# Windowed top-32 attention layer on one core: where the weights' exponential is taken, the width of the denominators' products, and the engine that finishes the last 256 tokens

### What does this kernel compute?

```
h = layernorm(x) * (1 + ca) + sa                 # x: 2 x 2048 x 128
q = relu(h @ enc_q);  v = relu(h @ enc_v)        # 8 heads of 16
for each head, each token t:
    dist = sqrt(sum((q[t-j] - q[t])^2 * metric) + 1e-8),  j = 0..63, causal
    topd, top_idx = the 32 nearest of the window
    infl = exp(-topd);  infl /= infl.sum() + 1e-8
    context = infl @ v[top_idx] + gate * 0.1 * (q_unit @ U @ V)
    out = q * context
x = x + ga * (out @ decoder)
h = layernorm(x) * (1 + cb) + sb
x = x + gb * (real(ifft(fft(h) @ w)) + bias)
```

### What does the change do?

`U` is now Relu(R / TAKEN - 2^-30), with `R` = TAKEN = -2^100 where a key is taken: 1 for what is taken, 0 for the rest. ScalarE takes exp(-Y) in place as soon as the root is there (`decay`), and GpSimd multiplies it by `U` into the frame `W`. The denominators' products run over all four streams at once: 8 products of 256 columns in place of 32 of 64. For the last round, VectorE alone adds 1e-8, takes the reciprocal, scales, adds `G` and multiplies by the query, reading both products from PSUM, between its bodies 15 and 16. The diff below is cut: of ScalarE's body it shows the second and third group (the first and fourth are changed alike), and the last round's removal from ScalarE's and GpSimd's parts is left out.

```diff
-LEFT_OUT = 1024.0
+LEFT_OUT = -2.0 ** -30
...
-            def exponent(n, u):
+            def weigh(n, u):
 
                 if known(n, GROUPS):
+                    need(pool, decay_ready, n + 1)
                     need(pool, left_out_ready, n + 1)
-                    g.tensor_tensor(Y[:, u % 2], Y[:, u % 2], U[:, u % 2], ALU.add).then_inc(exponent_ready, 1)
+                    need(pool, wt_ready, n - 3)
+                    w = W[:, u * GB:(u + 1) * GB]
+                    frame = bass.AP(tensor=w.tensor, offset=w.offset + u * GQ,
+                                    ap=[list(w.ap[0]), [P + QB, GB], [1, SPAN]])
+                    g.tensor_tensor(frame, Y[:, u % 2], U[:, u % 2], ALU.mult).then_inc(weights_ready, 1)
...
-                    a.activation(Y[:, u % 2], Y[:, u % 2], ACT.Exp, scale=0.5)
+                    a.activation(Y[:, u % 2], Y[:, u % 2], ACT.Exp, scale=0.5).then_inc(dist_ready, 1)
...
                     a.activation(U[:, u % 2], R[:, u % 2], ACT.Relu, bias=eps[:, 3:4],
-                                 scale=LEFT_OUT / -OUTSIDE).then_inc(left_out_ready, 1)
-
-            def weigh(n, u):
+                                 scale=1.0 / TAKEN).then_inc(left_out_ready, 1)
+
+            def decay(n, u):
 
                 if known(n, GROUPS):
-                    need(act, exponent_ready, n + 1)
...
-                    a.activation(frame, Y[:, u % 2], ACT.Exp, scale=-1.0).then_inc(weights_ready, 1)
+                    need(act, dist_ready, n + 1)
+                    a.activation(Y[:, u % 2], Y[:, u % 2], ACT.Exp, scale=-1.0).then_inc(decay_ready, 1)
...
                 distance(n + 1, 1)
+                decay(n + 1, 1)
 
                 left_out(n + 1, 1)
                 modulate(i - 2)
-                weigh(n + 1, 1)
                 scores(n + 3, 3)
                 weights_t(n + 1, 1, i)
                 result(i - 2)
                 ln_distance(n + 2, 2)
                 values(i)
                 distance(n + 2, 2)
+                decay(n + 2, 2)
 
                 left_out(n + 2, 2)
                 residual(i - 1)
                 inverse_norm(i)
-                weigh(n + 2, 2)
...
+            def last_product():
+
+                dve.wait_ge(context_ready, SUPERS)
+                dve.wait_ge(o_ready, LAST)
+                dve.wait_ge(heb_ready, SUPERS)
+                then(v.tensor_scalar(DEN[:], pD, 1e-8, None, ALU.add))
+                then(v.reciprocal(RD[:], DEN[:]))
+                then(v.tensor_tensor(CR[:], pC, RD[:], ALU.mult))
+                then(v.tensor_tensor(CG[:], CR[:], G[:], ALU.add))
+                need(dve, att_ready, LAST)
+                v.tensor_tensor(O[:].rearrange("p (s t) -> p s t", s=NS), CG[:].rearrange("p (s t) -> p s t", s=NS),
+                                streams(Q, column(LAST), SQ), ALU.mult).then_inc(last_o_ready, 1)
...
-                    for s in range(NS):
-                        for e in range(2):
-                            for h in range(4):
-                                t.matmul(pD[h * PQ:(h + 1) * PQ, s * SQ:(s + 1) * SQ], ones[:, e, :],
-                                                WT[:, :, s, :, 2 * h + e], start=(e == 0), stop=(e == 1))
+                    for e in range(2):
+                        for h in range(4):
+                            own = WT[:, :, :, :, 2 * h + e]
+                            taken = bass.AP(tensor=own.tensor, offset=own.offset,
+                                            ap=[list(own.ap[0]), [QB * NH, NS], [P, SLOTS], [NH, QB]])
+                            t.matmul(pD[h * PQ:(h + 1) * PQ], ones[:, e, :], taken, start=(e == 0), stop=(e == 1))
```

More of the change, by code:

```diff
@@ L225, in build @@
         left_out_ready = sem("left_out_ready")
-        exponent_ready = sem("exponent_ready")
+        dist_ready = sem("dist_ready")
+        decay_ready = sem("decay_ready")
         weights_ready = sem("weights_ready")
@@ L250, in build @@
         o_ready = sem("o_ready")
+        last_o_ready = sem("last_o_ready")
         att_ready = sem("att_ready")
@@ L264, in build @@
         LAG = 2
+        LAST = SUPERS - 1
         def need(eng, s, value):
@@ L350, in distance @@
                                     S[:, u % 2], ALU.subtract).then_inc(dist2_ready, 1)
-            def exponent(n, u):
+            def weigh(n, u):
                 if known(n, GROUPS):
+                    need(pool, decay_ready, n + 1)
                     need(pool, left_out_ready, n + 1)
-                    g.tensor_tensor(Y[:, u % 2], Y[:, u % 2], U[:, u % 2], ALU.add).then_inc(exponent_ready, 1)
+                    need(pool, wt_ready, n - 3)
[3 more added lines that the diff above has]
+                    g.tensor_tensor(frame, Y[:, u % 2], U[:, u % 2], ALU.mult).then_inc(weights_ready, 1)
             def refined(k):
-                if known(k, SUPERS):
+                if known(k, LAST):
                     need(pool, den_ready, k + 1)
@@ L417, in body @@
                 n = NU * i
-                exponent(n - 1, 3)
+                weigh(n - 1, 3)
                 distance(n, 0)
@@ L423, in body @@
                         squares(w)
-                exponent(n, 0)
+                weigh(n, 0)
                 distance(n + 1, 1)
@@ L427, in body @@
                 refined(i - 1)
-                exponent(n + 1, 1)
+                weigh(n + 1, 1)
                 scaled(i - 1)
@@ L433, in body @@
                 ahead(i, 2)
-                exponent(n + 2, 2)
+                weigh(n + 2, 2)
                 distance(n + 3, 3)
@@ L643, in body @@
                 left_out(n - 1, 3)
-                weigh(n - 1, 3)
                 scores(n + 1, 1)
@@ L649, in body @@
                 distance(n, 0)
+                decay(n, 0)
                 left_out(n, 0)
-                weigh(n, 0)
                 denominator(i - 1)
@@ L681, in body @@
                 distance(n + 3, 3)
+                decay(n + 3, 3)
             act.wait_ge(cleared, 2)
@@ L894, in body @@
                     dve.sem_clear(top8_found)
-            run(body)
+            for i in range(SUPERS):
+                body(i)
+            last_product()
+            for i in range(SUPERS, SUPERS + LAG):
+                body(i)
         @block.tensor
@@ L1051, in attention @@
                     t.matmul(pA, ident, X[:, 2 * k:2 * k + 2, :], start=True, stop=False)
-                    need(pe, o_ready, k + 1)
+                    need(pe, o_ready if k < LAST else last_o_ready, k + 1 if k < LAST else 1)
                     for c in range(2):
```

### What did one profiled run look like?

How to read it: one execution, slowest core, us unless ns; L and a number is a source line. 1 busy time by engine, 2 the same in 40 slices (tenths; PEclk the granted TensorE clock), 3 DMA queues, 4 the chain that set the end, 5 groups by cost and what they waited for, 6 DMA issues and landing times.

```text
span 420.3 us, 16111 instructions
## 1 busy us (share of the span) xinstructions
PE 296.4 (71%) x5530; PEld 227.4 (54%) x5530; DVE 377.8 (90%) x3280; ACT 276.3 (66%) x729; POOL 256.2 (61%) x357
## 2 busy tenths in 40 slices
PE   3866656787876868685858687877768686858363
PEld 3523445565655656564737465656556565647253
DVE  4999999999989899999999999999999989999500
ACT  2684765676675768576767676776767586766632
POOL 2245456757675858575766757675758575856440
PEclk9989689689698989798988989898989898988786
DMA  8300000000000000000000000000000000000000
GB/s 267 78 0 3 2 2 3 2 3 16 4 13 3 15 5 14 2 10 8 4 15 2 15 3 16 4 15 2 15 5 15 2 15 2 12 7 2 15 15 12
DMA packets 9234, 6.75 MB, mean 16 GB/s; under 512 B 448, under 2 KB 8768, under 8 KB 9152
## 3 DMA queue, kind: packets, MB, share of 16 engines
q1 hardware_dynamic: 8576, 4.20, 3.6%
q10 hardware_dynamic: 576, 1.52, 1.0%
HBM read 3.62 MB, written 2.10 MB: 14 GB/s over the span
## 4 chain that ended last, share of the span: by engine, by line
PE 38%; DVE 27%; ACT 21%; POOL 7%; issue 6%; DMA 1%; POOLq 0%; ACTq 0%; DVEq 0%
DVE R L834 12%; PE bank L1026 8%; PE bank L1032 7%; PE bank L1012 7%; DVE top L829 7%; ACT U L546 5%; POOL Y L356 3%; PE bank L1072 3%; ACT WT L563 2%; ACT Y L540 2%; PE bank L969 2%; PE bank L1074 2%; PE bank L1073 2%; ACT H L631 2%; DVE stats L843 2%
## 5 line engine op out<-in xcount | busy, mean ns | idle before, releaser
L834 DVE MATCH_REPLACE8 R<-top,R 128x67 f32<-128x67 f32 x768 | 154.9, 215 | 0.0
L829 DVE MAX8 top<-R 128x8 f32<-128x67 f32 x768 | 117.3, 216 | 0.0
L356 POOL TENSOR_TENSOR Y<-Y,U 128x268 f32<-128x268 f32 x64 | 48.2, 753 | 89.5 <-ACT U L546 89.5
L1012 PE MATMUL bank<-CO,W 128*128 128x128 f32 x256 | 46.3, 309 | 53.3 <-ACT W L557 53.3
L343 POOL TENSOR_TENSOR A<-Q,HM 128x512 f32<-128x512 f32 x64 | 68.6, 1072 | 3.6 <-DVE HM L734 3.6
L1012 PEld LDWEIGHTS bank<-CO,W 128*128 128x128 f32 x256 | 30.6, 153 | 59.8 <-ACT W L557 57.0
L834 DVE MATCH_VALUE_LOAD R<-top,R 128x8 f32 x768 | 61.7, 80 | 0.0
L563 ACT ACTIVATE WT<-bank 128x512 f32<-128x512 f32 x64 | 38.2, 597 | 33.1 <-PE bank L1012 31.3
L557 ACT ACTIVATE W<-Y 128x268 f32<-128x268 f32 x64 | 27.4, 428 | 39.5 <-POOL Y L356 39.5
L834 DVE MATCH_REPLACE8 R<-first,S 128x67 f32<-128x67 f32 x256 | 51.6, 215 | 0.0
L546 ACT ACTIVATE U<-R,eps 128x268 f32<-128x268 f32 x64 | 33.6, 525 | 25.6 <-DVE R L834 24.8
(11 more groups left out here) (129 smaller groups left out, 617.8 us busy)
## 6 DMA issues: line engine op xcount, KB each, us to landing
X<-x SPq DMA_DIRECT2D x8, 256.0 KB, 7.6
out<-OUT SPq DMA_DIRECT2D x16, 128.0 KB, 1.8
CO<-consts ACTq DMA_DIRECT2D x1, 537.5 KB, 6.7
WE<-weights ACTq DMA_DIRECT2D x1, 449.0 KB, 4.4
WE<-weights ACTq DMA_DIRECT2D x1, 433.5 KB, 7.3
CO<-consts ACTq DMA_DIRECT2D x1, 64.0 KB, 5.2
```

The lines of the kernel that those rows point to most:

```text
L356: g.tensor_tensor(Y[:, u % 2], Y[:, u % 2], U[:, u % 2], ALU.add).then_inc(exponent_ready, 1)
L829: v.max(found[:, k], src[:, u % 2, k]).then_inc(top8_found, 1)
L834: v.match_replace(R[:, u % 2, k], found[:, k], src[:, u % 2, k], TAKEN).then_inc(marked if r < ROUNDS - 1 else group_taken, 1)
L1012: last = t.transpose(pW[u % 2][:, k], W[:, u * GB + k], ident)
```

### How long did it take before?

| what | value |
|---|---|
| time, median of 3 | 421.43 us (421.31 to 421.81) |
| profiled execution: time, span | 422.04 us, 420.3 us |
| VectorE busy | 377.8 us (90%) |
| TensorE matmul busy | 296.4 us (71%) |
| ScalarE busy | 276.3 us (66%) |
| GpSimd busy | 256.2 us (61%) |

### What was predicted before the run?

VectorE's selection sets the pace but waits once a round for ScalarE's residual copy, so a longer chain lengthens every round. 421.4 + 7.5 - 1.6 - 4.0 = 423.3 us; predicted 423.0, range 411 to 427 us.

### What happened to the run time?

Run time went up by 0.68%.

The kernel takes 424.56 us (423.78 to 425.24, 9 runs) against 421.7 us (421.13 to 423.32, 9 runs) of the kernel before beside it: a ratio of 1.0068, 95% interval 1.0054 to 1.0081. It is slower by some 2.9 us, or 0.7%. The profiled execution has a span of 422.5 us, 2.2 us more than before.

What follows compares the result with a forecast made beforehand.

Steps and rivals of the forecast that it cites:

- +7.5 us for the exponentials: ScalarE's chain to the residual: early exponentials add 1.0 us a round, the removed one gives back 0.5; 15 rounds.
- -1.6 for the denominators: TensorE's denominators as 256-column products: a granted gain of 0.1 us a round, since the strided reading stays.
- -4.0 for the end: Last round finished on VectorE: five operations of about 2.4 us replace 5.9, saving 3.5 us, and W there 0.5.
- the other side: Faster, chance 0.37: number of passes is the denominators' cost, they fall to 1.2 us, chain 0.4 us a round shorter, 411 us.
- The growth of the chain: Chain behind VectorE's once-a-round wait for ScalarE's residual copy: 1.0 - 0.5 = +0.5 us a round, before the denominators' 0.1 gain.
- one hand-over of 0.5 us: Between U and TensorE's transposes: the late exponential's 0.44 us and 0.05 us of hand-over leave the chain once a round.
- The reason given: Strided reading, not pass count, looks like the denominators' cost: 0.47 ns a column against 0.27 in the contiguous scores.

### Why was the prediction right, and where it was not?

**The direction and the size.** 423.0 us in a range of 411 to 427 was forecast, 424.56 us was measured, against 421.7 of the kernel before. The main cause of the loss is the early exponential's place in ScalarE's program. With the exponential and its 0/1 factor alone the kernel took 427.66 us against 421.3. VectorE, which sets the pace, waits once in every 256 tokens for ScalarE's copy of the residual. That wait grew from 12.4 us in all to 16.8 us in the changed kernel, and to 17.5 us with the exponential alone, while VectorE's own work from its first wait of this kind to the last group is 306.2 us in every one of these kernels. (With only the end changed the wait was 11.0 us, so one such sum is good to some 1.4 us.) Putting one of the two exponentials, the third group's, behind the copy in the changed kernel brought it to 12.5 us and the kernel to 419.43 us, against 422.15 beside it.

That the sum came so near is in part luck. It had +7.5 us for the exponentials, -1.6 for the denominators and -4.0 for the end, +1.9 together. Each part alone measured +6.4, -0.6 (not clear of zero) and -2.3: the loss came smaller than forecast and so did both gains, and these errors in part cancel. The price for the other side does not follow from the prediction's own terms: denominators of 1.2 us in place of 1.92 against a growth of 0.5 shorten the chain by 0.2 us a round and not 0.4, which gives some 414 us and not 411.

**The growth of the chain.** It was forecast that two exponentials of 0.5 us each come into the chain and one hand-over of 0.5 us leaves it. In the trace each put 0.49 or 0.50 us between ScalarE's root of the distances and the 0/1 factor `U` behind it. At the residual the second counted 0.41, since the copy had stood 0.09 us longer behind that factor before, waiting for TensorE's product; the hand-over gave 0.40. From the fourth group's `U` to VectorE's statistics of the copied residual the chain went from 17.55 to 17.91 us, with the products 0.1 us shorter. That is +0.36 us in this round, where 0.4 was forecast; over the 15 rounds the wait grew by 0.29 us a round. The last `U` came 5.3 us late, where 5.9 was forecast with the denominators' gain, and 0.6 of the 5.3 were there before the first of these waits.

**The denominators.** It was forecast that 256-column products win hardly anything, 1.6 us, and that held: alone they gave 420.7 us against 421.3. That the number of passes is not the cost held too: fewer passes over the same 4096 columns took 1.89 us in place of 1.92. The reason given, that the strided reading is, rested on a column of 0.47 ns in the denominators and 0.27 in the scores, and these two were read at different clocks: the granted clock is 0.50 of 2.4 GHz in the one and 1.00 in the other. At 0.50 the scores take 1.05 us in place of 0.58, or 0.49 ns a column, no less than the denominators, and with contiguous reading the denominators still took 1.71 us of their 1.92. So at the clock that most of them have, the stride costs 0.2 us. At the full clock the reason stands better than its working: a round of the kernel with the exponential alone had its strided passes at 1.00 and took 1.85 us, or 0.45 ns a column, where the scores need 0.27. The strided passes take nearly the same time at either clock. That the stride holds them there is inferred from the scores; contiguous denominators at the full clock are in no run.

The Trainium skill, in "TensorE: Matmul & The Clock Gate", section "What's actually happening", has 1.2 GHz as TensorE's default, which activity lifts to 2.4; by that the trace agrees, with the products at 0.50 behind an almost idle stretch. The Trainium skill's page "SBUF — State Buffer", section "Door 1: The DMA port swizzle", says that each access which crosses to a new 16-byte line pays a penalty. The runs agree in sign: reading every eighth element cost 0.2 us in 1.92 at the lower clock, and at the full clock a strided column took 0.45 ns against a contiguous one's 0.27.

**The end.** The step was mis-sized: 4.0 us were forecast, 3.1 came. VectorE's five operations were estimated at 2.4 us and took 3.58, because the reciprocal of 128x256 took 1.75 us where the other four take 0.42 to 0.43 each; ScalarE and GpSimd had taken 5.90 for it. With the end alone the kernel took 419.01 us against 421.3.

**What the prediction did not see.** Two chains end at the residual. Beside ScalarE's own there is GpSimd's: its weights of the second group, five more operations, and TensorE's attention product. In the kernel before they ended within 0.1 us of each other, TensorE's the later (the product's last part ended at 368.11, the copy began at 368.15); in the changed kernel the product ended at 372.90 and the copy began at 373.29. With both exponentials moved behind the modulated norm and the residual, ScalarE's part was 0.95 us shorter, but GpSimd's weights had to wait for the moved exponential, the copy then waited for TensorE in 14 rounds (10.2 us), VectorE's wait was 18.1 us, and the kernel took 424.39 us, as if nothing had been moved.

### What carries over to other kernels?

Taking an operation off one hand-over puts it somewhere else in an in-order engine's program: ask what stands behind it there, and whether the pace-setting engine waits for that. When two chains end at one wait, work out both before moving anything: shortening one wins nothing beyond the point where the other is the later. And compare rates per column only between stretches with the same granted clock, then look in another round whether the rate follows the clock at all.

### What was not expected of the hardware?

Two dependent activations of 268 columns on ScalarE start 0.44 to 0.48 us apart (root to exponential, 366.49 to 366.96), where an independent one follows after 0.31 (362.22 to 362.53 before): the wait for the own result costs some 0.15 us on top. The reciprocal took 1.75 us for 256 columns, 4.2 times a product of that size (0.42 us).

On TensorE, fp32 passes whose columns lie 8 elements or more apart take nearly the same time at both granted clocks: 64 passes of 64 columns 1.85 to 1.93 us at 0.50 and 1.85 at 1.00, and 16 passes of 256 columns 1.85 to 1.93 and 1.82. The contexts' 64 passes, read with the same stride, took 2.03 to 2.11 us from start to start at either clock. Contiguous passes follow the clock: the 32 of the scores took 1.05 us at 0.50 and 0.58 at 1.00.
